# Two layers of attention and experts on one core: the split of the next block's exponentials behind pair 26 instead of pair 30 in VectorE's order

## The chip, the cores and the metric

The kernel runs on one core of a Trainium2 chip. The metric is the device time of one execution, in microseconds (us). TensorE does matrix products, ScalarE activations, VectorE and GpSimd elementwise work and reductions, SyncE the transfers of weights and results. Each engine works through its own list of instructions in order; the lists are tied to each other by semaphores alone, written by hand.

## The reference

x is 4 x 512 tokens of 128 channels. Two layers follow each other, each of the form x + attention(norm(x)) + experts(norm(x)). The change lies in the second layer's attention:

```
q = X Wq^T, k = X Wk^T                         # 64 channels
e = relu(rho(q[i] + k[j]))                     # rho: signed square root; for every pair i, j of tokens
scores[i, j] = sum_a e[i, j, a] * Wphi[a]
ex = exp(scores - max_j scores)
part1 = ex @ (X Wy^T + by)
Ew[i, a] = sum_j ex[i, j] * e[i, j, a]
part2 = Ew We^T + be * sum_j ex
attention = (part1 + part2) / (sum_j ex + 1e-9)
```

Beside it stand eight experts with biases, of which each token takes two: s = silu((x w1 * x w2) wg), y = s w3.

## The kernel before

The second layer goes through 32 blocks of 64 tokens (`MB`), numbered from 0. Within a block two tokens make a **pair**: their 64 channels each fill the 128 partitions, and the pair's features e against all 512 tokens j are one tile of 128x512 in `arena`. A block has 32 pairs, in 8 groups (`gg`) of 4 (`c`); in this text they are counted from 1, so pair 26 is (gg, c) = (6, 1), and pair 30 is (7, 1). The features of two blocks lie in `arena` at a time.

One block of attention takes these steps, spread over the engines and overlapped with the neighbouring blocks:

- **Features**: relu(k + q) of a pair. Two of each four come from GpSimd, as a cut (line 1308) and an add (line 1314), the others from VectorE (line 1037) or ScalarE (line 1178). They are made for the block after the next, as the pairs of this block set their tiles free. ScalarE then takes the roots, eight tiles at a time (line 1190).
- **Scores**: TensorE, line 1331.
- **Exponentials**: `exponentials` on ScalarE writes them in full precision to `ex` (line 1199) and in half precision to `exh` (line 1202).
- **The split**: VectorE, line 1103. From `exh` and `ex` it makes the half-precision tile `spread`, some rows of which hold the high part and the others the rest. Both its inputs are in SBUF.
- **Broadcast and reduction**: for each pair TensorE spreads two rows of `spread` over the 128 partitions into one of three PSUM banks (line 1344), and VectorE multiplies the pair's features with it and sums over j (line 1051, the instruction and a short read of its sum), which gives one column of Ew.

The broadcast of a pair waits until the pair three before it is reduced, because there are three banks. The first broadcast of the next block waits for the split and for pair 31, the second for pair 32.

The order on VectorE and TensorE is a table: after each pair the work at that (gg, c) is issued. On VectorE the `silu` calls (line 1083) stand behind pairs 29 and 31, and the split where `SPLIT_AT` says; the features behind pairs 7, 15, 19, 27 and 31. On GpSimd two `lift` instructions (line 1290, on the tile `s` of the experts) stand ahead of group 6 of the features; each group is two cuts and two adds; a block ends with two small copies (line 1282). A cut waits for the pair whose tile it takes. GpSimd makes features in blocks 0 to 29.

The split's own waits are for `exh` and for all broadcasts of the block before the present one:

```
def split(m, j, before=2):
    dve.wait_ge(exh_ready, m + 1)
    if before == 2:
        dve.wait_ge(bc_done, (m - 1) * PAIRS)
```

Of the kernel before, what the change touches and what calls it, by code (L numbers as in the profile page):

```python
# [100 lines left out]
def layers_kernel(nc, x, wqk, wv, gate0_w, gate0_b, w1, b1, w2, b2,  # L101
# [7 lines left out]
    with ExitStack() as ctx:  # L109
# [36 lines left out]
        with ExitStack() as first:  # L146
# [47 lines left out]
            second_route(nc, g, take)  # L194
        g.arena = sb("arena", [P, 2 * PAIRS * N])
        second_layer(nc, g, sb)


# [724 lines left out]
def second_layer(nc, g, sb):  # L923
# [24 lines left out]
    with ExitStack() as ctx:  # L948
# [71 lines left out]
            return not last or (late[1] == 1 and late[3] == 1)  # L1020


        SPLIT_AT, SILU_AT, LIFT_AT = (7, 1), ((7, 0), (7, 2)), 6
        AHEAD_EXP = (1, 0)

        def slot_parts(m):
# [526 lines left out]
```

## Time and profile before

| | |
|---|---|
| median of 3 runs | 1387.46 us (1384.8 to 1387.72) |
| the profiled execution | 1383.03 us |
| its span, first to last instruction | 1381.3 us |
| TensorE matmuls busy | 1210.2 us, 88% |
| VectorE busy | 1212.5 us, 88% |
| ScalarE busy | 1135.1 us, 82% |
| GpSimd busy | 888.8 us, 64% |
| TensorE's mean granted clock | 0.981 |
| HBM traffic over the span | 23 GB/s |

The profile gives every instruction's start and length. The span covers the first layer, about 400 us, and the second, whose 32 blocks fill the rest. An instruction that has started and is then held up shows as a longer one; it counts as busy. An instruction that waits for a semaphore starts late, and the idle time before it is given in brackets with what released it.

### The profile page before, as it was taken

To read this page: it belongs to the slowest core of one execution; us is meant where nothing else is said; L and a number is where in the kernel's file an instruction comes from. 1 tells how busy PE (TensorE), PEld (TensorE's weight loads), DVE (VectorE), ACT (ScalarE), POOL (GpSimd) and SP (SyncE) were. 2 spreads that over 40 slices of the span, in tenths; PEclk is the share of its full clock that TensorE was granted. 3 is DMA by queue.
4 is the path that set the end of the run, shared out by engine and by line. 5 is a ranking of instruction groups with operands and counts; after the bars stand their busy time and mean duration, and the time that the engine had idled before them with its cause. 6 is when DMAs were issued, how large, how long until landed. Compare 5 with 4: busy or idle time off the path is not lost.

```text
span 1381.3 us, 21175 instructions
## 1 busy us (share of the span) xinstructions
PE 1210.2 (88%) x6185; PEld 575.5 (42%) x6185; DVE 1212.5 (88%) x3409; ACT 1135.1 (82%) x1292; POOL 888.8 (64%) x1294
## 2 busy tenths in 40 slices
PE   3899999998659999888999989899988889998886
PEld 2577667676422333333333333333333333333333
DVE  5777989896778899999999999989999998999997
ACT  1776888886369998999999899999989999998950
POOL 0764733332007888888888788888888888888820
PEclk9999999999769999999999999999999999999998
DMA  6001100000000001000000100000000000001001
GB/s 193 9 11 24 30 1 0 0 1 1 20 0 16 20 20 28 23 27 20 20 20 20 32 23 24 20 20 20 20 31 27 20 21 20 20 21 31 28 20 35
DMA packets 38843, 32.36 MB, mean 23 GB/s; under 512 B 6150, under 2 KB 35609, under 8 KB 38738
## 3 DMA queue, kind: packets, MB, share of 16 engines
q1 hardware_dynamic: 37714, 29.76, 7.4%
q0 software_dynamic: 1024, 1.35, 0.6%
q8 instruction: 47, 0.77, 0.2%
q14 instruction: 58, 0.48, 0.1%
HBM read 29.10 MB, written 2.75 MB: 23 GB/s over the span
## 4 chain that ended last, share of the span: by engine, by line
DVE 35%; PE 32%; issue 5%; ACT 1%; POOL 0%; POOLq 0%; DVEq 0%; ACTq 0%
DVE arena L1051 21%; PE ps L1331 10%; PE ps L1344 9%; DVE arena L1037 5%; PE ps L1388 4%; PE ps L1408 4%; DVE s L1083 3%; DVE x L1094 2%; PE ps L1380 2%; PE ps L1362 2%; DVE spread L1103 2%; DVE nmax L1043 1%; PE ps L1366 1%; ACT arena L1190 1%; DVE shift L1045 0%
## 5 line engine op out<-in xcount | busy, mean ns | idle before, releaser
L1051 DVE SCALAR_TENSOR_TENSOR arena<-arena,ps 128x512 f32<-128x512 f32 x1024 | 663.8, 677 | 69.8 <-PE ps L1344 68.5
L1190 ACT ACTIVATE arena<-arena,eps 128x4096 f32<-128x4096 f32 x128 | 474.2, 3709 | 6.0 <-ACT arena L1178 5.7
L1308 POOL TENSOR_SCALAR arena<-kT,negq 128x512 f32<-128x512 f32 x480 | 344.0, 723 | 170.8 <-DVE arena L1051 161.8
L1344 PE MATMUL ps<-spread,sel 128*128 128x512 f16 x1024 | 357.9, 386 | 101.1 <-DVE arena L1051 95.0
L1314 POOL TENSOR_SCALAR arena<-arena,q 128x512 f32<-128x512 f32 x480 | 348.0, 735 | 22.4
L1344 PEld LDWEIGHTS ps<-spread,sel 128*128 128x128 f16 x1024 | 91.9, 97 | 491.5 <-DVE arena L1051 376.0
L1331 PE MATMUL ps<-arena,phi_cols 128*32 128x512 f32 x2048 | 276.3, 614 | 7.7 <-ACT arena L1190 7.7
L1178 ACT ACTIVATE arena<-kT,q 128x512 f32<-128x512 f32 x330 | 217.1, 712 | 44.3 <-DVE arena L1051 44.3
L462 POOL TENSOR_SCALAR kT<-kT,region 128x512 f32<-128x512 f32 x128 | 88.8, 694 | 155.6 <-DVE region L587 155.0
L512 ACT ACTIVATE kT<-ps,region 128x512 f32<-128x512 f32 x128 | 88.0, 687 | 59.4 <-DVE region L582 57.9
L1395 PE MATMUL ps<-z,wge 128*128 128x512 f32 x256 | 130.8, 593 | 0.3 <-DVE z L1077 0.3
L1037 DVE TENSOR_SCALAR arena<-kT,q 128x512 f32<-128x512 f32 x214 | 118.8, 577 | 0.3 <-PEq L789 0.3
L582 DVE TENSOR_REDUCE region<-ps 128x1 f32<-128x512 f32 x128 | 88.1, 689 | 24.8 <-PE ps L687 23.9
L592 DVE TENSOR_TENSOR pT_lo<-ps,pT_hi 128x512 fp32r<-128x512 f32 x128 | 86.9, 679 | 11.2 <-ACT pT_hi L525 10.9
L1331 PEld LDWEIGHTS ps<-arena,phi_cols 128*32 128x32 f32 x2048 | 41.2, 109 | 116.5 <-issue 104.0
L702 PE MATMUL ps<-ident,kT 128*128 128x128 f32 x512 | 77.4, 274 | 9.3 <-DVE pT_lo L592 9.2
L1051 DVE DVE_READ_ACCUMULATOR arena<-arena,ps 128x1 f32 x1024 | 80.2, 78 | 0.0
L702 PEld LDWEIGHTS ps<-ident,kT 128*128 128x128 f32 x512 | 61.3, 140 | 44.8 <-issue 20.1
L525 ACT ACTIVATE pT_hi<-ps 128x512 fp32r<-128x512 f32 x128 | 75.6, 590 | 2.9 <-PE ps L702 2.2
L1380 PE MATMUL ps<-xnT,w1e 128*128 128x512 f32 x128 | 68.2, 615 | 5.0 <-DVE x L1155 5.0
L1408 PEld LDWEIGHTS ps<-w3e,s 128*128 128x128 f32 x512 | 67.8, 193 | 1.6
L1388 PE MATMUL ps<-xnT,w2e 128*128 128x512 f32 x128 | 67.3, 608 | 0.3 <-DVE z L1077 0.3
(196 smaller groups left out, 1714.9 us busy)
## 6 DMA issues: line engine op xcount, KB each, us to landing
wge<-in_e_wg SPq DMA_DIRECT2D x32, 256.0 KB, 2.7
w1e<-in_e_w SPq DMA_DIRECT2D x32, 128.0 KB, 2.1
w2e<-in_e_w SPq DMA_DIRECT2D x32, 128.0 KB, 2.1
w3e<-in_e_w SPq DMA_DIRECT2D x32, 128.0 KB, 2.1
region<-in_w SPq DMA_DIRECT2D x1, 2048.0 KB
out<-x SPq DMA_DIRECT2D x4, 256.0 KB, 2.8
region<-in_wqk SPq DMA_DIRECT2D x1, 512.0 KB, 4.7
region<-in_wv SPq DMA_DIRECT2D x1, 512.0 KB, 5.4
```

Source lines behind the costliest of these rows:

```text
L702: ins = pe.transpose(ps[:, TBK[late % 2], m * P:(m + 1) * P], ex[:, late % 4, m * P:(m + 1) * P], g.ident[:])
L1037: dve.tensor_scalar(feat[:, j, QUADS * gg + c, :], kT[:, bass.ds(b * N, N)], q2[:, bass.ds(pair0 + GROUPS * c + gg, 1)], 0.0, ALU.add, ALU ...
L1051: dve.scalar_tensor_tensor(feat[:, j, k, :], feat[:, j, k, :], 1.0, psB[:, k % BANKS, :], ALU.mult, ALU.mult, accum_out=sums[:, j, gg, c:c ...
L1178: act.activation(feat[:, j, QUADS * gg + c, :], kT[:, bass.ds(b * N, N)], ACT.Relu, bias=q2[:, bass.ds(pair0 + GROUPS * c + gg, 1)]).then_ ...
L1190: act.activation(grp, grp, ACT.Sqrt, bias=eps[:]).then_inc(e_ready, 2)
L1308: pool.tensor_scalar(feat[:, j, QUADS * gg + c, :], kT[:, b * N:(b + 1) * N], HUGE, negq[:, b % 2, at - b * N // 2:at - b * N // 2 + 1], A ...
L1314: pool.tensor_scalar(f, f, 1.0, q2[:, at:at + 1], ALU.mult, ALU.add).then_inc(pool_feat, 1)
L1331: ins = pe.matmul(psS[32 * c:32 * (c + 1), :], phi_cols[:, gg, :], feat[:, j, QUADS * gg + c, :], start=(gg == 0), stop=(gg == GROUPS - 1))
L1344: pe.matmul(psB[:, k % BANKS, :], sel[:, gg, c, :], spread[:, j, :], start=True, stop=True).then_inc(bc_done, 1)
L1388: pe.matmul(psX, w2[:, f * P:(f + 1) * P], xnT[:, bass.ds(m // E * N, N)], start=True, stop=True).then_inc(right_done, 1)
L1395: ins = pe.matmul((psZ, psX)[f], wg[:, half * DFF + f * P:half * DFF + (f + 1) * P], z[:, half, :], start=(half == 0), stop=(half == 1))
L1408: ins = pe.matmul(psY[:, i * D:(i + 1) * D], s[:, f, i * P:(i + 1) * P], w3[:, f * D:(f + 1) * D], start=(f == 0), stop=(f == GT - 1))
```

## The change

One entry of the table of positions changes, so that `split(m + 1, ...)` is issued behind (6, 1) and not (7, 1) in every block but the last.

```diff
-        SPLIT_AT, SILU_AT, LIFT_AT = (7, 1), ((7, 0), (7, 2)), 6
+        SPLIT_AT, SILU_AT, LIFT_AT = (6, 1), ((7, 0), (7, 2)), 6
```

VectorE's order from pair 25 to pair 32 of a block and on into the next, before (L1051 are the pair reductions, L1037 a feature, L1083 the silu, L1103 the split):

```order
L1051 SCALAR_TENSOR_TENSOR arena,sums<-arena,ps 128x512 x3
L1037 TENSOR_SCALAR arena<-kT,q 128x512
L1051 SCALAR_TENSOR_TENSOR arena,sums<-arena,ps 128x512 x2
L1083 SCALAR_TENSOR_TENSOR s<-ps,bge,s 128x512
L1051 SCALAR_TENSOR_TENSOR arena,sums<-arena,ps 128x512
L1103 SCALAR_TENSOR_TENSOR spread<-exh,split_by,ex 128x512
L1051 SCALAR_TENSOR_TENSOR arena,sums<-arena,ps 128x512
L1083 SCALAR_TENSOR_TENSOR s<-ps,bge,s 128x512
L1037 TENSOR_SCALAR arena<-kT,q 128x512
```

The same stretch of VectorE's order with the change:

```order
L1051 SCALAR_TENSOR_TENSOR arena,sums<-arena,ps 128x512 x2
L1103 SCALAR_TENSOR_TENSOR spread<-exh,split_by,ex 128x512
L1051 SCALAR_TENSOR_TENSOR arena,sums<-arena,ps 128x512
L1037 TENSOR_SCALAR arena<-kT,q 128x512
L1051 SCALAR_TENSOR_TENSOR arena,sums<-arena,ps 128x512 x2
L1083 SCALAR_TENSOR_TENSOR s<-ps,bge,s 128x512
L1051 SCALAR_TENSOR_TENSOR arena,sums<-arena,ps 128x512 x2
L1083 SCALAR_TENSOR_TENSOR s<-ps,bge,s 128x512
L1037 TENSOR_SCALAR arena<-kT,q 128x512
```

The split has moved ahead of pairs 27 to 30, of the feature behind pair 27 and of the first silu. Pairs 31 and 32, the second silu and the feature behind pair 31 have the same work ahead of them as before. The orders of TensorE, ScalarE, GpSimd and SyncE are the same in both kernels.

## Rows read from the trace of the kernel before

**Rows 1.** The chain that ended last, its shares of the span by engine.

```profile
DVE 35%; PE 32%; issue 5%; ACT 1%; POOL 0%; POOLq 0%; DVEq 0%; ACTq 0%
```

**Rows 2.** Busy times in eight stretches of 100 us, 500 to 1300: their sum and mean.

```profile
sum 800.00, PE 721.28 PEld 275.58 DVE 744.39 ACT 745.24 POOL 660.63; mean PE 90.16 PEld 34.45 DVE 93.05 ACT 93.15 POOL 82.58
```

**Rows 3.** Timeline of TensorE, blocks 16 and 17: start, length, what, [idle before, releaser].

```profile
923.63 0.82 PE L1344 MATMUL ps<-spread,sel 128*128 128x512 f16 x3
...
926.25 0.38 PE L1344 MATMUL ps<-spread,sel 128*128 128x512 f16 x1 [0.81 <-DVE arena L1051]
...
927.83 0.39 PE L1344 MATMUL ps<-spread,sel 128*128 128x512 f16 x1 [0.20 <-DVE arena L1051]
...
957.88 0.60 PE L1344 MATMUL ps<-spread,sel 128*128 128x512 f16 x2 [0.20 <-DVE arena L1051]
```

**Rows 4.** Timeline of ScalarE in block 16.

```profile
915.88 0.68 ACT L1202 ACTIVATE exh<-ps,shift 128x512 f16<-128x512 f32 x1
...
925.58 3.70 ACT L1190 ACTIVATE arena<-arena,eps 128x4096 f32<-128x4096 f32 x1
```

**Rows 5.** Timeline of VectorE in block 16, from pair 27.

```profile
921.26 0.68 DVE L1051 SCALAR_TENSOR_TENSOR arena<-arena,ps 128x512 f32<-128x512 f32 x1
...
921.87 0.49 DVE L1037 TENSOR_SCALAR arena<-kT,q 128x512 f32<-128x512 f32 x1
...
923.49 0.08 DVE L1051 DVE_READ_ACCUMULATOR arena<-arena,ps 128x1 f32 x1
...
924.76 0.74 DVE L1103 SCALAR_TENSOR_TENSOR spread<-exh,split_by,ex 128x512 f16<-128x512 f16 x1
...
926.03 0.07 DVE L1051 DVE_READ_ACCUMULATOR arena<-arena,ps 128x1 f32 x1
...
926.69 0.47 DVE L1037 TENSOR_SCALAR arena<-kT,q 128x512 f32<-128x512 f32 x1
```

**Rows 6.** Timeline of GpSimd, blocks 16 and 17; rows of one start merge more instructions.

```profile
918.48 0.69 POOL L1308 TENSOR_SCALAR arena<-kT,negq 128x512 f32<-128x512 f32 x1 [0.18 <-DVE arena L1051]
...
920.60 0.62 POOL L1290 TENSOR_SCALAR s<-s 128x512 f32<-128x512 f32 x1
920.60 1.21 POOL L1290 TENSOR_SCALAR s<-s 128x512 f32<-128x512 f32 x2
921.90 0.93 POOL L1308 TENSOR_SCALAR arena<-kT,negq 128x512 f32<-128x512 f32 x1
...
923.60 1.36 POOL L1314 TENSOR_SCALAR arena<-arena,q 128x512 f32<-128x512 f32 x2
925.05 1.00 POOL L1308 TENSOR_SCALAR arena<-kT,negq 128x512 f32<-128x512 f32 x1
...
926.82 0.91 POOL L1314 TENSOR_SCALAR arena<-arena,q 128x512 f32<-128x512 f32 x1
...
932.52 1.35 POOL L1308 TENSOR_SCALAR arena<-kT,negq 128x512 f32<-128x512 f32 x2 [0.53 <-DVE arena L1051]
```

**Rows 7.** Timeline of GpSimd and VectorE in block 0: lifts, feature behind pair 27.

```profile
439.89 1.21 POOL L1290 TENSOR_SCALAR s<-s 128x512 f32<-128x512 f32 x2
...
440.59 0.79 DVE L1037 TENSOR_SCALAR arena<-kT,q 128x512 f32<-128x512 f32 x1
```

**Rows 8.** Timeline of GpSimd and VectorE in block 21, at the split.

```profile
1075.34 0.69 POOL L1308 TENSOR_SCALAR arena<-kT,negq 128x512 f32<-128x512 f32 x1
...
1075.38 1.20 DVE L1103 SCALAR_TENSOR_TENSOR spread<-exh,split_by,ex 128x512 f16<-128x512 f16 x1
```

**Rows 9.** All splits: count, ns least/median/most; who waited: us, times.

```profile
L1103 DVE SCALAR_TENSOR_TENSOR spread<-exh,split_by,ex x32: 740/741/1197, 414.3 to 1344.7; 128x512 f16<-128x512 f16 x32
...
  PEld ps L1344: 60.3, 32
```

**Rows 10.** Timeline of GpSimd and VectorE in block 0, behind pair 15.

```profile
430.08 0.97 POOL L1314 TENSOR_SCALAR arena<-arena,q 128x512 f32<-128x512 f32 x1
...
430.10 0.48 DVE L1037 TENSOR_SCALAR arena<-kT,q 128x512 f32<-128x512 f32 x1
```

## Prediction

> **What bounds the kernel now.** I read the chain of work that ended last first: the second layer's pair reductions on VectorE (line 1051) and the matmuls of TensorE share it, 35% and 32% [rows 1]. The busy times from 500 to 1300 us say the same: VectorE 93, TensorE 90 of each 100 us [rows 2]. So neither is the bound for all of a block; they take turns. I then read one steady block, block 16, on each engine; the other steady blocks repeat it to about 0.02 us. One block lasts 30.05 us: TensorE's second broadcast of a new block starts at 927.83 and 957.88 [rows 3]. That broadcast had waited 0.20 us for pair 32 of the old block. From there TensorE has work without a gap and VectorE waits for it, up to pair 13 or 14. From then on to pair 32 VectorE runs back to back (a pair every 0.61 us) and TensorE waits. Whatever lengthens VectorE's work between pair 15 and pair 32 therefore lengthens the block one for one, through that wait for pair 32.
>
> The reader is to see three more things. First, the split's operands are there long before: the half-precision exponentials end at 915.88 + 0.68 = 916.56 [rows 4]. Secondly, VectorE and GpSimd hold each other up. Third, GpSimd's phase against VectorE is set anew in every block, since its cuts wait for pairs: at 918.48 for pair 22, at 932.52 for pair 5 of the next block [rows 6].
>
> **The mutual hold-up, in rows.** A feature of VectorE (line 1037) takes 0.47 when it stands free, as at 926.69 [rows 5]. In block 0 a feature at 440.59 met GpSimd's second lift (line 1290), which ended at 439.89 + 1.21 = 441.10; it took 0.79, so it got going at 440.91, 0.19 before that end [rows 7]. The split itself does so too: the one at 1075.38, behind a cut of 1075.34 to 1076.03, took 1.20 where the median is 0.741 [rows 8, 9], and got going at 1075.84, again 0.19 before the end. The other way round, GpSimd's cut at 925.05, begun inside the split (924.76 to 925.50), took 1.00 and not 0.69, and ended 0.55 after the split [rows 5, 6]; the cut at 921.90 met the feature of 921.87 and ended at 922.83, 0.47 after the feature's 922.36. The pair reductions, one operand of which is in PSUM, keep their 0.61 us steps beside the same GpSimd work.
>
> **The change, step by step.** It removes and adds no instruction. The split of about 0.66 us (start to start) goes from behind pair 30 to behind pair 26, so pairs 27 to 30, a feature and the first silu come 0.66 later and pair 31 comes when it did, if each still takes its old time. Its own waits cost nothing: the exponentials ended 4.7 us before 921.26, and the broadcasts whose completion it asks for belong to the last block. On TensorE the broadcast of pair 32 asks for pair 29, whose sum is read by 923.49 + 0.08 = 923.57 [rows 5] and, with the split ahead and 0.35 from step (a), by 924.58. It was the last of three that ended at 923.63 + 0.82 = 924.45 [rows 3]; now it starts about 924.63 and ends, at 0.38 each, at 925.01, 0.56 later. The next broadcast waits for pair 31 anyhow, through an idle 0.81 before 926.25 [rows 3]; that cover hides the 0.56, and without it 0.56 a block would be due. ScalarE's next root starts at 925.58 [rows 4] and asks for a feature that is done by 923.4. No DMA is issued by a moved step.
>
> What does not stay is where the split meets GpSimd.
>
> (a) The split now starts at 921.26. GpSimd's second lift runs from 921.81 - 0.62 = 921.19 to 920.60 + 1.21 = 921.81 [rows 6], so it is there first, by 0.07; at a lead of 0.04 GpSimd had it in block 21 [rows 8]. By the 0.19 rule of the rows, the split gets going at 921.62: **0.35 us late** (0.36 by these rounded rows), taking about 1.09. The Trainium skill (SBUF — State Buffer, Who interferes with whom) says that a VectorE instruction with two SBUF inputs, or one in a 2-port mode, and GpSimd exclude each other for the whole instruction. Taken to the recorded end it would make this 0.55 and the whole change some 6 us dearer; the trace has the waiting one start 0.19 sooner, and I go by the trace.
>
> (b) The split ends at 922.35, pair 27 starts at 922.27, the feature behind it at 922.88. GpSimd's first cut, due at 921.90, now waits for the split and ends 0.55 after it, at 922.90; its next starts 0.02 before that, 922.88. This is a tie. In block 0 GpSimd's add is recorded 0.02 ahead of a feature (430.08, 430.10) and yet the feature ran through in 0.48, the add taking 0.97 [rows 10]; at 0.04 ahead GpSimd won [rows 8]. So I give the feature to VectorE, at its present cost of 0.49 [rows 5]: nothing added.
>
> (c) GpSimd's second cut is then held up by that feature and ends 0.47 to 0.55 after 923.36, at 923.83 to 923.91. From here its row runs free, since the split no longer stands at 924.76: a gap of 0.09, two adds in 1.36 [rows 6], 0.09, two cuts in 1.36, 0.09. Its next adds start at 926.82 to 926.91 and the first ends at 927.51 to 927.60.
>
> (d) VectorE's feature behind pair 31 comes at 926.69 + 0.35 = 927.04, inside that add. Today it comes 0.13 before the add at 926.82 and takes 0.47. Now it gets going at 927.32 to 927.41: **0.28 to 0.37 us late**.
>
> Pair 32 thus ends 0.35 + 0.33 = 0.68 us later (0.63 to 0.73). GpSimd itself ends its last add at about 928.4, as today, and finds its pairs of the next block done, so the next block starts in the old phase. It has this shape in blocks 1 to 29, in which GpSimd makes features: 29 x 0.68 = 19.7 us. Block 0 already pays 0.32 at the feature [rows 7], which becomes the split's; I put 0.2 us for it. Block 30 has no features to make and its lift is long past: nothing. Sum: **19.9 us**. The profiled execution took 1383.03 us, so 1402.9 on its own scale. The median of the runs is 1387.46, 4.4 above the profiled one; on that scale it is 1387.46 x 1402.9/1383.03 = **1407 us**, 1.4% slower. What a measurement of this kernel can tell from no change is about 0.2%, 2.8 us.
>
> **Bounds of what is not shown.** No row has the split behind a lift. From below: the split wins at 921.26 and pays nothing; then GpSimd is held up, its last cut ends near 927.08, and the feature behind pair 31 (926.69) pays 0.19: 5.5 us in 29 blocks. From above: (a) with the 0.46 of the split at 1075.38 and (b) lost. I take the middle value since the lift has held up a feature by just this rule [rows 7].
>
> **The rivals.**
> - *The tie goes to GpSimd.* The feature behind pair 27 waits for all of the second cut, 922.88 + 0.69 - 0.19 = 923.38, 0.50 late; GpSimd then runs free, and the feature behind pair 31 comes at 927.52, in the second add (ending 927.93), 0.21 late. 0.35 + 0.48 + 0.21 = 1.04, 30 us: 1418. For it: the tie is within 0.01. Against it: the feature of block 0 [rows 10]. The Trainium skill's rule in the section named above is that whoever issues first holds the ports, which read by recorded starts would decide for GpSimd at a hair's lead; the trace shows a feature winning from 0.02 behind [rows 10].
> - *Only the first stall lasts.* If GpSimd's adds stand some 0.3 us otherwise than worked out, the feature behind pair 31 slips in ahead of them: 0.35 x 29 = 10 us, 1397. With the lower bound above, 1393, this is one family.
> - *Nothing changes.* The split slides in and GpSimd's work does not meet it. It would need the lift to take part in no hold-up; the feature of block 0 speaks against that [rows 7]. 1387.
> - *Faster.* The trace books 60.3 us of weight-load waits in 32 cases to the split [rows 9]. If TensorE really waited for the split there, an earlier split would give back the idle 0.81 each block [rows 3]: 30 x 0.81 = 24 us, 1363. It decides if the broadcast's other condition, pair 31, is met sooner. It is not: pair 31's sum is read by 926.03 + 0.07 = 926.10 [rows 5], 0.15 before the matmul of 926.25, whose own row names a pair [rows 3], while the split had ended at 925.50; and the broadcast after it needs pair 32 anyhow.
>
> **How the numbers follow.** Both stalls as worked out 0.60 (1404 to 1410); tie to GpSimd 0.12; one stall or less 0.16; nothing changes 0.07; faster 0.05. The range 1395 to 1419 takes in the first two and most of the third. Slower 0.88, same 0.07, faster 0.05.
>
> **What would show it.** In the profile after: the splits' median near 1.09 and not 0.741; GpSimd's first cut of group 6 near 1.00; the feature behind pair 31 at 0.75 to 0.85 and not 0.47; the broadcasts at 927.83 and 957.88 some 30.74 apart; VectorE's busy time up by about the 20 us, since a held instruction counts as busy. It is wrong if GpSimd's lift comes after the split, if the tie falls the other way, or if another wait, of ScalarE's, hides VectorE's delay.

## The result, and the profile after

| | before | after |
|---|---|---|
| median of 3 runs | 1387.46 us | 1402.62 us (1400.34 to 1402.84) |
| the profiled execution | 1383.03 us | 1402.84 us |
| VectorE busy | 1212.5 us | 1232.1 us |
| TensorE busy | 1210.2 us | 1222.5 us |

The ratio of the runs is 1.0124, interval 1.0098 to 1.015: the change makes the kernel 1.2% slower. Forecast were 1407 us and a range of 1395 to 1419. TensorE's mean granted clock is 0.979 where it was 0.981, and from 500 to 1300 us it is 1.00 in both traces, so the clock does not carry the difference. The ratios here and below leave out two slow executions, one of the kernel before at 1568.04 us (granted clock 0.749) and one of the kernel with the last feature behind pair 32 at 6541.47 us.

VectorE issues the same instructions and is busy 20 us longer. All splits of the kernel after in one line (count, ns least/median/most), to be set beside [rows 9]:

```profile
L1103 DVE SCALAR_TENSOR_TENSOR spread<-exh,split_by,ex x32: 743/1091/1105, 414.3 to 1360.1; 128x512 f16<-128x512 f16 x32
...
  PEld ps L1344: 6.4, 1
```

The median split takes 1.091 us and not 0.741. The weight loads that the profile booked to the split, 60.3 us in 32 cases, are one case now, though nothing was won by it: the broadcast that they belong to waits for a pair's reduction, as before (936.62 below, 926.25 in [rows 3]). TensorE's 12 us more lie in the broadcasts (369 us busy, 358 before): three of them filled 0.82 us together at 923.63 [rows 3]; now the third, of 934.66 below, stands apart from the other two.

Block 16 on VectorE after the change (start, length, what; its clock is 10.04 us ahead of [rows 5], so 931.30 answers to 921.26):

```profile
931.30 1.09 DVE L1103 SCALAR_TENSOR_TENSOR spread<-exh,split_by,ex 128x512 f16<-128x512 f16 x1
932.31 0.68 DVE L1051 SCALAR_TENSOR_TENSOR arena<-arena,ps 128x512 f32<-128x512 f32 x1
932.91 0.08 DVE L1051 DVE_READ_ACCUMULATOR arena<-arena,ps 128x1 f32 x1
932.91 0.48 DVE L1037 TENSOR_SCALAR arena<-kT,q 128x512 f32<-128x512 f32 x1
...
937.07 0.78 DVE L1037 TENSOR_SCALAR arena<-kT,q 128x512 f32<-128x512 f32 x1
```

And GpSimd in the same stretch, to be set beside [rows 6]:

```profile
930.64 1.21 POOL L1290 TENSOR_SCALAR s<-s 128x512 f32<-128x512 f32 x2
931.95 1.92 POOL L1308 TENSOR_SCALAR arena<-kT,negq 128x512 f32<-128x512 f32 x2
933.96 1.37 POOL L1314 TENSOR_SCALAR arena<-arena,q 128x512 f32<-128x512 f32 x2
935.42 1.36 POOL L1308 TENSOR_SCALAR arena<-kT,negq 128x512 f32<-128x512 f32 x2
936.87 1.53 POOL L1314 TENSOR_SCALAR arena<-arena,q 128x512 f32<-128x512 f32 x2
```

The lifts run from 930.64 to 931.85; the split of 931.30 falls into the second and takes 0.35 too long. The two cuts, 1.60 before, take 1.92, held up by the split and by the feature of 932.91. The two cuts of group 7, one of which the split used to hold up, run free in 1.36. The feature behind pair 31, at 937.07, comes 0.20 after the add of 936.87 has begun and takes 0.78 and not 0.47.

TensorE's broadcasts at the turn of the blocks, for [rows 3]:

```profile
933.66 0.78 PE L1344 MATMUL ps<-spread,sel 128*128 128x512 f16 x2
934.66 0.39 PE L1344 MATMUL ps<-spread,sel 128*128 128x512 f16 x1 [0.22 <-DVE arena L1051]
...
936.62 0.38 PE L1344 MATMUL ps<-spread,sel 128*128 128x512 f16 x1 [0.58 <-DVE arena L1051]
...
938.50 0.39 PE L1344 MATMUL ps<-spread,sel 128*128 128x512 f16 x1 [0.50 <-DVE arena L1051]
...
969.22 0.39 PE L1344 MATMUL ps<-spread,sel 128*128 128x512 f16 x1 [0.51 <-DVE arena L1051]
```

From 938.50 to 969.22 is a block of 30.72, where it was 30.05. On block 16's scale the broadcast that waits for pair 31 starts 0.33 later (936.62 - 10.04 = 926.58, for 926.25), and the wait for pair 32 has grown by 0.30: 0.63 together, and with the rounding of these rows the 0.65 of the block.

### The profile page after: what moved, and what is told of

The parts are those of the page before. It is cut to its first block, busy times and chain, and to the rows that moved or that the text cites. A ratio compares the mean times of both kernels' runs of the same rounds, so it can differ in the third digit from the quotient of the medians.

```text
span 1401.1 us, 21175 instructions
## 1 busy us (share of the span) xinstructions
PE 1222.5 (87%) x6185; PEld 579.4 (41%) x6185; DVE 1232.1 (88%) x3409; ACT 1141.6 (81%) x1292; POOL 890.8 (64%) x1294
## 3 DMA queue, kind: packets, MB, share of 16 engines
q0 software_dynamic: 1024, 1.35, 0.6%
## 4 chain that ended last, share of the span: by engine, by line
DVE 36%; PE 31%; issue 5%; ACT 1%; POOL 0%; POOLq 0%; DVEq 0%; ACTq 0%
DVE arena L1051 21%; PE ps L1331 10%; PE ps L1344 8%; DVE arena L1037 6%; PE ps L1388 4%; PE ps L1408 4%; DVE s L1083 3%; DVE spread L1103 2%; PE ps L1380 2%; PE ps L1362 2%; DVE x L1094 2%; DVE nmax L1043 1%; PE ps L1366 0%; ACT arena L1190 0%; DVE shift L1045 0%
## 5 line engine op out<-in xcount | busy, mean ns | idle before, releaser
L1051 DVE SCALAR_TENSOR_TENSOR arena<-arena,ps 128x512 f32<-128x512 f32 x1024 | 663.9, 677 | 70.1 <-PE ps L1344 68.8
L1344 PE MATMUL ps<-spread,sel 128*128 128x512 f16 x1024 | 369.1, 388 | 108.6 <-DVE arena L1051 102.4
L1037 DVE TENSOR_SCALAR arena<-kT,q 128x512 f32<-128x512 f32 x214 | 128.4, 622 | 0.3 <-PEq L789 0.3
L1051 DVE DVE_READ_ACCUMULATOR arena<-arena,ps 128x1 f32 x1024 | 80.6, 79 | 0.0
L702 PEld LDWEIGHTS ps<-ident,kT 128*128 128x128 f32 x512 | 61.2, 140 | 44.9 <-issue 19.8
L1408 PE MATMUL ps<-w3e,s 128*128 128x128 f32 x512 | 69.2, 279 | 0.0
```

What stands on the lines that cost most here:

```text
L702: ins = pe.transpose(ps[:, TBK[late % 2], m * P:(m + 1) * P], ex[:, late % 4, m * P:(m + 1) * P], g.ident[:])
L1037: dve.tensor_scalar(feat[:, j, QUADS * gg + c, :], kT[:, bass.ds(b * N, N)], q2[:, bass.ds(pair0 + GROUPS * c + gg, 1)], 0.0, ALU.add, ALU ...
L1051: dve.scalar_tensor_tensor(feat[:, j, k, :], feat[:, j, k, :], 1.0, psB[:, k % BANKS, :], ALU.mult, ALU.mult, accum_out=sums[:, j, gg, c:c ...
L1344: pe.matmul(psB[:, k % BANKS, :], sel[:, gg, c, :], spread[:, j, :], start=True, stop=True).then_inc(bc_done, 1)
L1408: ins = pe.matmul(psY[:, i * D:(i + 1) * D], s[:, f, i * P:(i + 1) * P], w3[:, f * D:(f + 1) * D], start=(f == 0), stop=(f == GT - 1))
```

## Experiments

The median of the kernel before, run beside each set, was 1384.46, 1384.33 and 1386.22 us. A block's length is the distance between the starts of its first pair's reduction and the next block's, from the trace; blocks 1 to 29 have one length (its median is given), apart from block 21 of the kernels with the split behind pair 30, where nothing else is said. Before it was 30.06 us, after 30.71.

**The kernel before, again.** No edit.

> The kernel before, unchanged, once more, to see how steady its blocks are from one execution to the next. The traces put the change at 19.8 us (1383.03 against 1402.84), the medians at 15.2. If the difference lies in the blocks (a near-tie, such as the feature behind pair 27, which starts 0.04 us before GpSimd's cut, going the other way in some executions), some blocks here last 0.4 to 0.5 us longer than 30.06, and their place shows it. If it lies outside, all blocks but one or two last 30.06 again.

Measured: 1384.63 us, ratio 1.0008 (0.9991 to 1.0024), its ten executions from 1381.65 to 1387.52. The blocks last 30.05 us, block 21 again 30.84 (30.85 before). No near-tie flips. What differs is outside: the second layer's first reduction comes 2.5 us later than in the first trace (418.23 and 415.70), block 0 lasts 29.93 and not 31.10, and what follows the start of block 31 is 0.7 us shorter. So executions of one program differ by some 6 us from end to end while the steady blocks agree to 0.02.

**Split behind pair 28.**

```diff
-        SPLIT_AT, SILU_AT, LIFT_AT = (7, 1), ((7, 0), (7, 2)), 6
+        SPLIT_AT, SILU_AT, LIFT_AT = (6, 3), ((7, 0), (7, 2)), 6
```

> Split behind pair 28. Theory of the hold-up: the split (now at about 922.9 on block 16's scale) comes just at the border of GpSimd's two cuts of group 6, which started at 921.90 and 922.82; a reckoning of both engines' rows with the rule of 0.19 us gives a block 0.1 us longer than before, most of it at the split, so 1387 to 1394 us. Rival, that the moved order itself costs (pairs 28 to 30 late for the other engines), in proportion to how far the split is moved: two of four pairs, half of the 0.66 us a block, 1397 us.

Measured: 1396.45 us, ratio 1.0099 (1.0079 to 1.0119). By its time this is the rival's figure, and the forecast of the hold-up, 1387 to 1394, missed. The trace tells them apart all the same, since the blocks come in two lengths: 30.71 us in 20 of blocks 1 to 29 and 30.18 in nine. The order is the same in all of them. One of the longer, block 8, VectorE and then GpSimd:

```profile
686.12 0.50 DVE L1037 TENSOR_SCALAR arena<-kT,q 128x512 f32<-128x512 f32 x1
686.55 0.67 DVE L1051 SCALAR_TENSOR_TENSOR arena<-arena,ps 128x512 f32<-128x512 f32 x1
687.15 0.08 DVE L1051 DVE_READ_ACCUMULATOR arena<-arena,ps 128x1 f32 x1
687.15 1.16 DVE L1103 SCALAR_TENSOR_TENSOR spread<-exh,split_by,ex 128x512 f16<-128x512 f16 x1
```

```profile
686.17 0.93 POOL L1308 TENSOR_SCALAR arena<-kT,negq 128x512 f32<-128x512 f32 x1
...
687.09 0.69 POOL L1308 TENSOR_SCALAR arena<-kT,negq 128x512 f32<-128x512 f32 x1
```

And one of the shorter, block 9:

```profile
716.83 0.47 DVE L1037 TENSOR_SCALAR arena<-kT,q 128x512 f32<-128x512 f32 x1
717.23 0.67 DVE L1051 SCALAR_TENSOR_TENSOR arena<-arena,ps 128x512 f32<-128x512 f32 x1
717.84 0.07 DVE L1051 DVE_READ_ACCUMULATOR arena<-arena,ps 128x1 f32 x1
717.84 0.74 DVE L1103 SCALAR_TENSOR_TENSOR spread<-exh,split_by,ex 128x512 f16<-128x512 f16 x1
```

```profile
717.85 1.21 POOL L1308 TENSOR_SCALAR arena<-kT,negq 128x512 f32<-128x512 f32 x1
```

In block 8 GpSimd's cut begins at 687.09, 0.06 before the split, and the split takes 1.16. In block 9 the first cut was held up 0.05 us longer, the second begins at 717.85, 0.01 after the split, and now the split takes 0.74 and the cut 1.21. So 0.07 us in who comes first makes 0.42 us of VectorE's time, and 0.53 us of the block; most of the remaining 0.11 is the feature behind pair 31, which takes 0.69 in the longer and 0.61 in the shorter blocks. An order that made pairs late would have made them late in both. My reckoning had let the first cut end 0.55 us after the feature, the rule for a split; met by a feature that has only just begun, it ends 0.47 after it, as in [rows 5, 6], and that put the wrong engine first in 20 blocks. In the nine others it came out as reckoned, 0.12 us over before.

**Split behind pair 25.** `SPLIT_AT = (6, 0)`; in the last block, which has no split, the entry is left out so that the silu at that place stays.

> Split behind pair 25, a pair earlier than in the changed kernel. Theory of the hold-up: it starts at about 920.65, shortly after GpSimd's first lift (920.60 to 921.21) has begun, waits until 0.19 us before its end, 0.37 us, and the row that follows is as in the changed kernel: 0.65 us a block, the same time as the changed kernel within 0.2%, 1401 to 1408 us. Rival, the order itself: five pairs late and not four, 0.83 us a block, 1412 us.

Measured: 1403.82 us, ratio 1.0158 (1.0133 to 1.0183), the block 30.78 us, 0.72 over before; its median split takes 1.10, the feature behind pair 31 0.85. The hold-up theory's figure, and not 1412.

**The changed kernel with short lifts.** GpSimd's lifts work on 64 columns. The kernel leaves out the lift of the other 448, so its result is not that of the layer; it serves for its times alone.

```diff
-                        pool.tensor_scalar(s[:, f, :], s[:, f, :], 1.0, 1.0, ALU.mult, ALU.add).then_inc(lifted, 1)
+                        pool.tensor_scalar(s[:, f, 0:64], s[:, f, 0:64], 1.0, 1.0, ALU.mult, ALU.add).then_inc(lifted, 1)
```

> The changed kernel, with GpSimd's two lifts working on 64 of the 512 columns (the other columns of s stay as the tanh left them; the order of all engines is that of the changed kernel). Theory of the hold-up: with the lifts gone in 0.1 us each, the split meets only the first cut of group 6, which now starts about 920.9 and ends at 921.6: it is held up 0.1 to 0.15 us and not 0.35, and the feature behind pair 31 meets GpSimd elsewhere; in all 0.1 to 0.3 us a block over before, 1390 to 1396 us. Rival, the order itself: nothing of that kind depends on the lifts' length, 1402 us as the changed kernel.

Measured: 1397.65 us, ratio 1.0099 (1.0078 to 1.012), between the two forecasts; mine missed. GpSimd and VectorE, block 16:

```profile
931.39 0.46 POOL L1290 TENSOR_SCALAR s<-s 128x64 f32<-128x64 f32 x2
...
931.95 0.69 POOL L1308 TENSOR_SCALAR arena<-kT,negq 128x512 f32<-128x512 f32 x1
```

```profile
932.04 1.14 DVE L1103 SCALAR_TENSOR_TENSOR spread<-exh,split_by,ex 128x512 f16<-128x512 f16 x1
```

Two lifts of an eighth of the columns take 0.46 us and not the 0.2 that I had put, so the cut begins 0.09 before the split, and holds it up by 0.39 in the lift's place. At the feature behind pair 31 the stall is 0.20 and not 0.31. 0.39 + 0.20 = 0.59; the block lasts 30.63, 0.57 over before. The rule held; the reckoning of when the cut comes did not. As a test between the theories this run is weak, since the hold-up only changed hands.

**The split with one input in PSUM.** This is the test of the mechanism by itself: same place, same length, same lifts. The kernel leaves the exponentials' remainder out of `spread`, so its result is not that of the layer either. It also has one wait more, for the tanh of the experts.

```diff
+                    if before:
+                        dve.wait_ge(tanh_ready, m * GT - 1)
-                    dve.scalar_tensor_tensor(spread[:, j, :], exh[:], g.split_by[:], ex[:, j, :],
+                    dve.scalar_tensor_tensor(spread[:, j, :], exh[:], g.split_by[:], psZ if before else ex[:, j, :],
```

> The changed kernel, but the split takes its second input from the PSUM bank of the first silu's operand in place of ex (so the exponentials' remainder is left out of spread; same engine, place, length and number of elements, one input in SBUF and not two). Theory of the hold-up: the split takes 0.74 us again, beside the same lift; GpSimd's cut of 921.90 is no longer held up by it. What remains is the feature behind pair 31, which finds GpSimd's adds about 0.3 us earlier than before: 0.3 us a block, 1391 to 1397 us. Rival, that the split's place costs by what it makes late: 1402 us as the changed kernel.

Measured: 1392.61 us, ratio 1.0055 (1.0037 to 1.0073). First the group of these splits (busy us, mean ns), then VectorE and GpSimd in block 16:

```profile
L1105 DVE SCALAR_TENSOR_TENSOR spread<-exh,split_by,ps 128x512 f16<-128x512 f16 x31 | 22.8, 735 | 0.0
```

```profile
928.45 0.73 DVE L1105 SCALAR_TENSOR_TENSOR spread<-exh,split_by,ps 128x512 f16<-128x512 f16 x1
...
933.90 0.77 DVE L1037 TENSOR_SCALAR arena<-kT,q 128x512 f32<-128x512 f32 x1
```

```profile
927.79 1.21 POOL L1292 TENSOR_SCALAR s<-s 128x512 f32<-128x512 f32 x2
929.10 1.60 POOL L1310 TENSOR_SCALAR arena<-kT,negq 128x512 f32<-128x512 f32 x2
...
932.25 1.35 POOL L1310 TENSOR_SCALAR arena<-kT,negq 128x512 f32<-128x512 f32 x2
933.69 1.52 POOL L1316 TENSOR_SCALAR arena<-arena,q 128x512 f32<-128x512 f32 x2
```

The split starts at 928.45, 0.66 us after the start of the first lift and so inside the second, as in the changed kernel (931.30 - 930.64 = 0.66), and takes 0.73. The block lasts 30.37 us, 0.34 less than after. What is left over before, 0.31, is the feature behind pair 31, held up by 0.30. So the hold-up at the split goes with its second SBUF input, and the moved order costs nothing that the feature's hold-up does not explain. The Trainium skill (SBUF — State Buffer, Who interferes with whom) says that a VectorE instruction with at most one SBUF input, outside the 2-port modes, does not contend with GpSimd; by this run the trace agrees, 0.735 us against 1.091.

The feature meets the add here by another way than in the changed kernel, though the 0.3 us are alike. Counted from the start of the first lift, the feature comes at 6.09 us before, 6.43 after and 6.11 here, the add at 6.22, 6.23 and 5.90 [rows 5, 6]. In the changed kernel GpSimd is where it was: it gains 0.31 at the cuts of group 7, which no split holds up any more (1.36 for 1.67), and loses 0.32 at those of group 6 (1.92 for 1.60). VectorE is late there by the first stall, and without that lateness the feature would still come ahead of the add. With the input in PSUM VectorE is on time and GpSimd early, since the split holds it up at neither place (cuts of 1.60 and 1.35). So the second stall of the changed kernel rests on the first as well as on the hold-up that is gone at 924.76.

**The changed kernel, the last feature behind pair 32.** Features are issued where a table says. This edit serves the next runs too, with other entries and with the split at its old place:

```diff
+        FEATURE_C = [2, 2, 2, 2, 2, 2, 2, 3]
...
-                                    feature(*late[0:3], c)
+                                    feature(*late[0:3], 2 if c == FEATURE_C[gg] else 0)
```

> The changed kernel with the feature that stands behind pair 31 moved behind pair 32. Theory of the hold-up: the split keeps its 0.35 us, the feature (0.39 us and its hold-up of 0.31) leaves the stretch that TensorE waits for: 0.35 - 0.39, so a block of 30.0 us, 1380 to 1390 us. If the second stall were not on the path, it would stay near 1402 less 11 us (the feature's own 0.39): 1391.

Measured: 1384.81 us over seven executions, of which six lie from 1379.60 to 1387.45; ratio 0.9997 (0.9977 to 1.0017). The block is 30.12 us, the median split 1.08. The feature takes 0.84 where it stands now, held up even longer, yet outside the stretch that TensorE waits for. Against after, 0.59 us a block are gone. It fits the second stall being on the path, though not exactly: 0.39 + 0.31 would be 0.70. The kernel with this feature behind pair 32 and the split behind pair 30, below, gives the cleaner comparison.

**Feature behind pair 14, split behind pair 30.** `FEATURE_C = [2, 2, 2, 1, 2, 2, 2, 2]`.

> The kernel before (split behind pair 30) with the feature that stands behind pair 15 moved behind pair 14, where VectorE has an idle 0.34 us and GpSimd is between two cuts. Theory: its hold-up of 0.43 us goes, and its own 0.39 falls into the idle time; TensorE's own work then limits part of it: 0.4 to 0.7 us a block less, 1365 to 1376 us. If hold-ups of a feature did not lie on the path that sets the end, 1385 us.

Measured: 1360.75 us, ratio 0.984 (0.9819 to 0.986), below the forecast of 1365 to 1376, which missed. VectorE before, block 16, and then in this kernel, from the reduction of pair 14:

```profile
909.85 0.69 DVE L1051 SCALAR_TENSOR_TENSOR arena<-arena,ps 128x512 f32<-128x512 f32 x1
...
910.88 0.69 DVE L1051 SCALAR_TENSOR_TENSOR arena<-arena,ps 128x512 f32<-128x512 f32 x1 [0.34 <-PE ps L1344]
911.50 0.08 DVE L1051 DVE_READ_ACCUMULATOR arena<-arena,ps 128x1 f32 x1
911.50 0.90 DVE L1037 TENSOR_SCALAR arena<-kT,q 128x512 f32<-128x512 f32 x1
912.32 0.67 DVE L1051 SCALAR_TENSOR_TENSOR arena<-arena,ps 128x512 f32<-128x512 f32 x1
```

```profile
895.58 0.69 DVE L1052 SCALAR_TENSOR_TENSOR arena<-arena,ps 128x512 f32<-128x512 f32 x1
896.20 0.08 DVE L1052 DVE_READ_ACCUMULATOR arena<-arena,ps 128x1 f32 x1
896.20 0.48 DVE L1038 TENSOR_SCALAR arena<-kT,q 128x512 f32<-128x512 f32 x1
896.62 0.69 DVE L1052 SCALAR_TENSOR_TENSOR arena<-arena,ps 128x512 f32<-128x512 f32 x1
897.23 0.08 DVE L1052 DVE_READ_ACCUMULATOR arena<-arena,ps 128x1 f32 x1
897.23 0.68 DVE L1052 SCALAR_TENSOR_TENSOR arena<-arena,ps 128x512 f32<-128x512 f32 x1
```

From pair 14 to pair 16 it was 912.32 - 909.85 = 2.47 and is 897.23 - 895.58 = 1.65. The feature stands where VectorE was idle for 0.34, and is not held up (0.48 and not 0.90). The block lasts 29.33, 0.73 less.

**Feature behind pair 32, split behind pair 30.** `FEATURE_C = [2, 2, 2, 2, 2, 2, 2, 3]`.

> The kernel before (split behind pair 30) with the feature behind pair 31 moved behind pair 32. It leaves VectorE's stretch ahead of pair 32, 0.39 us a block, and comes at the start of the next block, where VectorE waits for TensorE anyhow; there it may be held up by GpSimd's adds and make pair 1 late for TensorE's fourth broadcast by up to 0.3 us. 1374 to 1384 us.

Measured: 1375.93 us, ratio 0.9929 (0.9905 to 0.9953); the block 29.79, 0.27 less. The feature takes 0.49 there. Set beside the run with the split behind pair 26 (30.12), it gives the price of the split's move with this feature out of the way: 0.33 us a block, the first stall alone. With the feature behind pair 31 the move costs 0.65, so the other 0.32 is the feature's hold-up.

**Both features moved.** `FEATURE_C = [2, 2, 2, 1, 2, 2, 2, 3]`, once with the split behind pair 30 and once behind pair 26, on one chip beside each other.

> Both features moved (behind pair 14 and behind pair 32), the split behind pair 30. One alone took 0.8 us off a block (1360.75 us), the other 0.3 (1375.93). They lie at different places of VectorE's stretch, with GpSimd set in phase again between them, so they should add: 1384 - 23.5 - 8.5, 1352 us; 1350 to 1358. If TensorE's own work becomes the bound of the whole block, less: 1360.

> The same with the split behind pair 26. Theory of the hold-up: GpSimd's phase at the lifts is set by its cut for pair 22 as before, so the split is still 0.07 us too late for the second lift and waits 0.35 us: 0.35 x 29 = 10 us over the run beside it, 1362 us. If the hold-up comes from GpSimd's phase as left by the feature behind pair 15, it is gone: 1352 us.

Measured: 1355.18 us, ratio 0.9777 (0.9751 to 0.9803), with the split behind pair 30: 2.2% faster than the kernel before, the best of these kernels. With the split behind pair 26: 1361.62 us, ratio 0.9838 (0.9812 to 0.9863). Blocks of 29.06 and 29.38. The median split takes 0.743 in the one and 1.080 in the other. The 0.32 us between the blocks is the first stall, 0.34, once more; the executions as a whole lie 6 us apart where 10 were expected, in part because block 21 is 0.8 us longer in the one alone.

## Why the prediction was right, and where it missed

**What bounds.** Right, but for a detail: VectorE's last wait for TensorE stands ahead of pair 15 (0.34 us at 910.88) and not at pair 13 or 14. VectorE's extra time ahead of pair 32 went into the block one for one: 0.35 at the split and 0.31 at the feature, 0.65 on the block.

**The split's waits and TensorE's cover.** Right. Nothing waited for the split itself. The broadcast of pair 32 ended at 934.66 + 0.39 - 10.04 = 925.01, as forecast. TensorE stood idle 0.58 before the next block's first broadcast, where 0.81 + 0.35 - 0.56 = 0.60 followed from the steps.

**(a) The split meets the second lift.** Right, 0.35 forecast and 0.35 measured; with one input in PSUM it vanishes.

**(b) The tie behind pair 27.** Right in all 30 blocks: the feature took 0.47 to 0.51. It was close, and the split behind pair 28 shows what it would have cost to lose such a tie.

**(c), (d) The feature behind pair 31.** Right in place and in its way, 0.31 where 0.28 to 0.37 was forecast: GpSimd's add comes at 936.87 - 10.04 = 926.83, where it stood before, and the feature 0.34 later than before.

**The sum.** Here it missed. The block grew by 0.65 and not by 0.35 + 0.33 = 0.68. In blocks 1 to 29 that is 0.65 x 29 = 18.9 us in place of 19.7, less 0.8 that I had not seen: in the kernel before, block 21 lasts 30.85, since its split came late, behind GpSimd's cut [rows 8]; with the split behind pair 26 block 21 is like the others. By the starts of their blocks the two traces differ by 18.2 there. Block 0 cost 0.1 and not 0.2. The profiled executions differ by 19.8, the sum's 19.9, but 1.4 us of that lie after the start of block 31, where the change does nothing and the repeated kernel differed by 0.7 as well. That 19.8 met 19.9 so closely is in part luck: the blocks fell short of the sum by 1.5, and the end of the execution made up for it.

**From the sum to the median.** This step, 1387.46 x 1402.9/1383.03 = 1407, overshot by 4.4 us. It took 1387.46 for the middle of the kernel before. In the three later sets the medians of the same kernel were 1384.46, 1384.33 and 1386.22 us; 42 executions, those of these sets and of the repeat, with the one of 1568.04 left out, have a median of 1384.5, and 1384.5 + 18.3 is 1402.8. That the three runs of before were on the high side of a spread of some 6 us is the likely cause. How far the spread of the three runs after adds to it stays open.

**The rivals.** "Faster" rested on waits booked to the split, 60.3 us: they left the table and no time was won. "Nothing changes", "one stall" and "tie to GpSimd" are excluded by the median split of 1.091, the feature's 0.78 and 0.48.

## What to carry to other kernels

Before a VectorE instruction with two SBUF inputs, or a fast SBUF to SBUF one, is moved, look up what GpSimd does at the very place where it will stand, and walk both engines' rows on from there, since a hold-up that is taken away sets the other engine earlier for the next meeting, and one that is added sets it later. In an order in which two engines take turns as the bound, put such work into the stretch where its engine waits anyhow: one feature moved by one pair was worth 1.6% here, the whole change 1.2%. And forecast from the steady blocks, not from a median of three.

## What the runs showed of the hardware

- Who comes first decides, within hundredths: with GpSimd 0.06 us ahead the split took 1.16 us, with it 0.01 behind 0.74, and GpSimd's cut 1.21 in its place. By the recorded starts the border is not quite at zero: at 0.02 ahead GpSimd lost to a feature [rows 10].
- Beside the same lift the split took 1.09 us with both inputs in SBUF and 0.73 with one in PSUM. The features, with one input and the output in SBUF, were held up too (0.78 for 0.47).
- A VectorE instruction held up by GpSimd got going 0.19 to 0.21 us before GpSimd's recorded end, in lifts, adds and cuts alike.
- Two lifts of GpSimd on 64 columns took 0.46 us together, two on 512 columns 1.21.
- Block 21 was 0.8 us longer than its neighbours in all five traces with the split behind pair 30 (the kernel before twice), in the same block, and in none with the split further forward. There VectorE begins pair 30 some 0.32 us late, after 0.24 us of idleness, and then loses to GpSimd's cut. What makes it late stays open.
